# A fused expert FFN and binary layer: two more tiles transposed by DMA, and work moved between DVE, ACT and POOL

## Chip, cores and metric

The kernel runs on one core of a Trainium2 chip. The metric is the device time of one execution in microseconds; the time before is the median of three runs. The trace is of one profiled execution, and times in it count from the first instruction (the span's start).

## What is computed

2048 tokens with 512 features, in two layers with a residual each. Products go through TensorE with every float operand split into a high and a low part, so that fp32 accuracy is kept.

```python
def reference(x, itok, ctx, L0_ffn_weight, L0_ffn_bias):
    # _layernorm(x) = (x - mean) / sqrt(var + eps); xattn: Wg = Wu = Wd = ctx, (4, 512, 512)
    expert_ids = minimum(clip(itok, 0, 24999) // 6250, 3)
    for e in range(4):
        g = silu(einsum('bsd,fd->bsf', h, ctx[e]))
        u = einsum('bsd,fd->bsf', h, ctx[e])
        y = einsum('bsf,df->bsd', g * u, ctx[e])
        out = where(expert_ids == e, y, out)
    x = x + out                                   # h = _layernorm(x)
    bw = where(w >= 0, 1.0, -1.0) * mean(abs(w), axis=1)
    return x + (einsum('bsi,oi->bso', _layernorm(x), bw) + L0_ffn_bias)
```

## The kernel before

Tokens are sorted by expert at the start (on DVE and TensorE) and gathered into 16 tiles of 128 rows. A tile that holds tokens of two experts is worked on once for each, which gives 19 items (0 to 18) for the first layer; the second layer has 16 tiles (0 to 15) and runs five items behind (LAG = 5). The order on each engine is written out by hand; engines meet at semaphores only.

One iteration `body(i)` stands for item i on each engine.

- TensorE (L936): product1(i), 12 matmuls of 512 columns into ps_z (high part by ct_hi, high part by ct_lo, low part by ct_hi); product3_parts(i-6), 8 matmuls in f16; product2(i-1), 12 matmuls into ps_y; four transposes of gu(i).
- ACT (L453): silu(i), part_hi(i-5) (the high part of the second norm, L438), hT_hi(i+1) (L423, converts what the DMA transposed into f32r), norm1(i+2) (L398), part1_hi(i+2) (L417), gT_hi(i) (L430), norm2(i-4) (L451).
- DVE (L715): gate(i) (L706), two value loads of tile numbers (L226), part_lo(i-5) (L683), hT_lo(i+1) (L676), scale_normed(i-6) (L692, the product times alpha), part1_lo(i+2) (L669), stats1(i+3) (L643, L645), residual(i-1) (L657, adds ps_y to the tile), stats2(i-4) (L662, L664), the low part of gT (L649). In bodies 3 and 4 DVE also makes the f16 signs half_sign16 (L734), and in bodies 7 and 8 the f32r signs half_sign (L738).
- POOL (L357): the powers for the norms (L307, L310), the sum out_rows(i-6) (L341) and its scatter by indirect DMA (L346), add_bias(i-4) (L332).
- SP: two transposing DMAs per iteration, 128 x 1024 in f16: parts of the second norm of tile i-5 (L262, into partsT, two buffers) and parts1 of the first norm of item i+2 (L254, one buffer; its wait asks that the former item's hT_hi and hT_lo are made). Both come from one queue, in this order. For the first norm this way is used from item 7 on (FIRST_BY_DMA); items before are transposed by TensorE.

For the second norm tiles 0 to 12 go by DMA (BY_DMA = 13). Tiles 13, 14 and 15 are transposed by TensorE at the end (transpose2, L844), split by ACT and DVE, and multiplied in f32r by half_sign (product3, L902), where rs2 is applied only in the scaling afterwards (L699). Tile 15 hangs on the last item, whose product2 is done in two column halves into ps_warm and ps_half; its own product is done in halves too, DVE adds (L810), and POOL issues the last scatter (L378). In the early part, written out below L749 and L947, residual(1) on DVE stands behind stats1(5), and product3_parts(0) in body 6 stands ahead of product2(5).

Of the kernel before, what the change touches and what calls it, by code (L numbers as in the profile page):

```python
# [42 lines left out]
def xattn_ffn(nc, x, token_ids, ctx_t, weight, weight_t, bias, out):  # L43
# [5 lines left out]
    with ctx:  # L49
# [475 lines left out]
        def _(dve):  # L525
# [146 lines left out]
            def make_hT_lo(j):  # L672

                dve.wait_ge(s_parts1T, 16 * (j - FIRST_BY_DMA + 1))
                dve.wait_ge(s_z, j)
                v.tensor_copy(hT_lo[:], parts1T[:, D:]).then_inc(s_hT_lo, 1)  # L676

# [16 lines left out]
            def scale(j, ps=ps_m):  # L694

                dve.wait_ge(s_m, j + 1)
                at_least(dve, s_out, j)
                dve.wait_ge(s_rs2, j + 1)
                v.scalar_tensor_tensor(scaled[:], ps[:], rs2[:, j:j + 1], alpha2[:], ALU.mult, ALU.mult)\  # L699
                 .then_inc(s_scaled, 1)  # L700

# [13 lines left out]
            def body(i):  # L715

                if has(i, NI):
                    gate(i)
# [17 lines left out]
                if i in SIGNS_TAIL:  # L736
                    for k in SIGNS_TAIL[i]:
                        v.tensor_scalar(half_sign[:, k], wt_raw[:, k], 0.0, -0.5, ALU.is_lt, ALU.add)\  # L738
                         .then_inc(s_sign, 1)
# [278 lines left out]
```

## Times and profile before

| | us |
|---|---|
| median of 3 runs | 176.47 (176.38 to 177.12) |
| the profiled execution | 176.31 |
| its span, first to last instruction | 174.5 |
| PE busy | 160.7 (92%) |
| DVE busy | 132.3 (76%) |
| POOL busy | 106.6 (61%) |
| ACT busy | 89.0 (51%) |

The profiled execution's own time is 1.8 us longer than its span. The granted TensorE clock was 0.993 of full speed over the span. In the timeline a row is: start in us, duration in us, engine, line, operation, what is written and read, and, in brackets, how long the engine was idle ahead of it and what released it. A series of matmuls on one line shows the time of the group with its modelled end, which overlaps the next.

### The profile page before, as it was taken

How to read it: one execution, taken by the hardware profiler on the slowest of the kernel's cores; microseconds unless marked ns; L12 is line 12 of the kernel's file. 1: busy time of each engine (PE TensorE's matmuls, PEld its weight loads, DVE VectorE, ACT ScalarE, POOL GpSimd, SP SyncE). 2: the span in 40 equal slices, each digit the busy share in tenths (PEclk: the TensorE clock that was granted, in tenths of full speed). 3: DMA queues.
4: the chain of work that ended last, by engine and by line, in shares of the span. 5: the costliest groups of instructions: out<-in, count | busy, mean ns of one | idle time of the engine just before them, and what ended most of it. 6: DMA issues, size and time to landing. Idle time of an engine off the chain costs nothing.

```text
span 174.5 us, 2906 instructions
## 1 busy us (share of the span) xinstructions
PE 160.7 (92%) x767; PEld 115.9 (66%) x767; DVE 132.3 (76%) x266; ACT 89.0 (51%) x147; POOL 106.6 (61%) x156
## 2 busy tenths in 40 slices
PE   4998999989997899999979999999999999999940
PEld 1435787768885577685748586867768686878730
DVE  3989887994869696969696786969678887438780
ACT  5464696746373737190828365482756636322400
POOL 4176677882061656466676867677686874727682
PEclk9999999999999999999999999999999999999997
DMA  3949999842006361617061734436173435600113
GB/s 106 376 128 283 355 397 392 257 127 58 0 2 134 70 129 52 121 41 160 21 131 63 173 60 122 89 95 121 68 171 60 124 69 111 122 0 4 60 60 120
DMA packets 33102, 21.95 MB, mean 126 GB/s; under 512 B 27712, under 2 KB 27712, under 8 KB 33088
## 3 DMA queue, kind: packets, MB, share of 16 engines
q1 hardware_dynamic: 30528, 13.38, 31.7%
q0 software_dynamic: 2560, 8.39, 14.4%
q8 instruction: 7, 0.11, 0.4%
q14 instruction: 7, 0.06, 0.2%
HBM read 11.02 MB, written 4.20 MB: 87 GB/s over the span
## 4 chain that ended last, share of the span: by engine, by line
PE 50%; DVE 17%; DMA 10%; issue 7%; ACT 6%; DVEq 2%; POOL 2%; SPq 2%; POOLq 1%; ACTq 0%
PE ps_y L855 12%; PE ps_z L855 11%; PE ps_m L926 8%; DMA raw<-raw 7%; PE ps_z L862 5%; PE ps_y L862 5%; PE ps_gT L836 3%; DVE bn L643 2%; DMA xs<-in_x,token_of 2%; DVEq L226 2%; DVE xs L657 2%; ACT silu L409 2%; DVE raw L669 2%; DVE bn L662 2%; SPq L262 2%
## 5 line engine op out<-in xcount | busy, mean ns | idle before, releaser
L341 POOL TENSOR_TENSOR out_rows<-xs,scaled 128x512 f32<-128x512 f32 x15 | 22.4, 1493 | 18.0 <-issue 15.2
L451 ACT ACTIVATE h<-xs,mv 128x512 f32<-128x512 f32 x16 | 11.6, 723 | 33.3 <-DVE mv L664 33.0
L926 PE MATMUL ps_m<-raw 128*128 128x512 f16 x104 | 24.7, 380 | 2.9 <-DMA raw<-raw 2.9
L307 POOL TENSOR_SCALAR var<-mv 128x1 f32<-128x1 f32 x35 | 7.4, 212 | 27.6 <-DVE mv L664 23.7
L855 PE MATMUL ps_y<-ct_hi,gT_hi 128*128 x72 | 22.2, 431 | 0.8 <-DVE xs L657 0.7
L299 POOL DMA_INDIRECT xs<-in_x,token_of x16 | 16.9, 1058 | 9.3 <-DVE token_of L595 5.3
L310 POOL TENSOR_TENSOR rs<-var,minus_half 128x1 f32<-128x1 f32 x35 | 20.1, 574 | 2.9
L855 PE MATMUL ps_z<-ct_hi,hT_hi 128*128 x72 | 21.2, 415 | 0.3 <-ACT hT_hi L426 0.3
L926 PEld LDWEIGHTS ps_m<-raw 128*128 128x128 f16 x104 | 9.2, 98 | 16.1 <-issue 4.3
L862 PE MATMUL ps_y<-ct_hi,gT_lo 128*128 x72 | 19.9, 397 | 0.0
L855 PE MATMUL ps_z<-ct_lo,hT_hi 128*128 x72 | 19.9, 395 | 0.0
L862 PE MATMUL ps_z<-ct_hi,hT_lo 128*128 x72 | 19.8, 397 | 0.0
L855 PE MATMUL ps_y<-ct_lo,gT_hi 128*128 x72 | 19.6, 394 | 0.0
L430 ACT ACTIVATE gT_hi<-ps_gT 128x512 fp32r<-128x512 f32 x18 | 10.7, 596 | 17.4 <-PE ps_gT L836 17.4
L332 POOL TENSOR_TENSOR xs<-xs,bias_bc 128x512 f32<-128x512 f32 x15 | 19.1, 1277 | 0.0
L346 POOL DMA_INDIRECT out_rows_dram<-out_rows,token_of x15 | 16.1, 1076 | 4.3 <-POOL out_rows L341 4.3
L706 DVE SCALAR_TENSOR_TENSOR gu<-ps_z,minus_in_unit,silu 128x512 f32<-128x512 f32 x12 | 9.0, 751 | 10.7 <-ACT silu L409 10.7
L855 PEld LDWEIGHTS ps_y<-ct_hi,gT_hi 128*128 128x128 f32 x72 | 13.1, 189 | 5.3 <-issue 1.9
L855 PEld LDWEIGHTS ps_z<-ct_lo,hT_hi 128*128 128x128 f32 x72 | 13.5, 188 | 3.5 <-issue 0.4
L657 DVE TENSOR_TENSOR xs<-ps_y,xs 128x512 f32 (+1 forms) x18 | 12.4, 690 | 4.3 <-PE ps_y L862 3.4
L855 PEld LDWEIGHTS ps_y<-ct_lo,gT_hi 128*128 128x128 f32 x72 | 13.5, 188 | 3.2
L862 PEld LDWEIGHTS ps_z<-ct_hi,hT_lo 128*128 128x128 f32 x72 | 13.4, 188 | 3.2
(163 smaller groups left out, 302.3 us busy)
## 6 DMA issues: line engine op xcount, KB each, us to landing
raw<-in_ctx_t SPq DMA_DIRECT2D x4, 1024.0 KB, 7.5
w_raw<-in_weight SPq DMA_DIRECT2D x1, 1024.0 KB, 12.8
wt_raw<-in_weight_t SPq DMA_DIRECT2D x1, 1024.0 KB, 15.9
raw<-raw SPq DMA_TRANSPOSE x25, 3.1
xs<-in_x,token_of POOLq DMA_INDIRECT x16, 4.8
bias_bc<-in_bias SPq DMA_DIRECT2D x1, 256.0 KB, 16.9
alpha<-alpha_dram SPq DMA_DIRECT2D x1, 256.0 KB, 5.0
out_rows_dram<-out_rows,token_of POOLq DMA_INDIRECT x15, 3.0
```

Source lines behind the costliest of these rows:

```text
L299: pool.indirect_dma_start(out=xs[:, j * D:(j + 1) * D], out_offset=None, in_=x, in_offset=bass.IndirectOffsetOnAxis(ap=token_of[:, j:j + 1 ...
L310: g.tensor_tensor(rs[:, j:j + 1], var[:, j:j + 1], minus_half[:], ALU.pow).then_inc(s_rs, 1)
L332: g.tensor_tensor(tile_of(xs, j), tile_of(xs, j), bias_bc[:], ALU.add).then_inc(s_xb, 1)
L341: g.tensor_tensor(out_rows[half][:], tile_of(xs, j), scaled[:], ALU.add).then_inc(s_out, 1)
L346: pool.indirect_dma_start(out=out, out_offset=bass.IndirectOffsetOnAxis(ap=places, axis=0), in_=rows[:], in_offset=None).then_inc(s_scatte ...
L430: a.activation(hi[:], ps_gT[:], ACT.Copy).then_inc(s_gT_hi, 1)
L451: a.activation(h2[:], tile_of(xs, j), ACT.Identity, bias=mv2[:, j, 0:1], scale=-1.0).then_inc(s_h2, 1)
L657: v.tensor_tensor(tile_of(xs, tile), ps[:], tile_of(xs, tile), ALU.add).then_inc(s_x1, 1)
L706: v.scalar_tensor_tensor(gu[:], z_bank(i)[:], z_scale(i), silu[:], ALU.mult, ALU.mult)\
L855: last = t.matmul(ps[:, cols], hi[:, k * P:(k + 1) * P], block, start=(start and k == 0), stop=(stop and k == KD - 1))
L862: last = t.matmul(ps[:, cols], lo[:, k * P:(k + 1) * P], block, start=False, stop=(stop and k == KD - 1))
L926: last = t.matmul(ps_m[:], block, half_sign16[:, k], start=(part == 0 and k == 0), stop=(part == 1 and k == KD - 1))
```

## The change

1. BY_DMA becomes 15: the second norm's parts of tiles 13 and 14 are made like those of the tiles before (part_hi on ACT, part_lo on DVE, transposing DMA, product3_parts in f16). transpose2, make_h2T_hi and `scale` go. Tile 14's product goes to ps_y.
2. hT_hi and hT_lo become one buffer, converted by one ACT operation of 1024 columns; DVE's make_hT_lo goes.
3. The signs half_sign are made by ACT from half_sign16, two in body 10 and two in body 12, behind norm2; DVE makes none in bodies 7 and 8.
4. DVE's two value loads stand ahead of the gate in each body.
5. residual(1) stands ahead of stats1(5).
6. product3_parts(0) stands behind product2(5).
7. At the end DVE adds tile 14 to its rows in place, and POOL only scatters them. The numbers 14 and 15 in the code are LAST_TILE - 1 and LAST_TILE.

```diff
-BY_DMA = NT - 3
+BY_DMA = NT - 1
...
+        hT = sb("hT", [P, 2 * D], f32r)
+        hT_hi, hT_lo = hT[:, 0:D], hT[:, D:]
...
-        SIGNS_TAIL = {7: FIRST_HALF, 8: SECOND_HALF}
+        SIGNS_TAIL = {10: FIRST_HALF, 12: SECOND_HALF}
...
                 sp.wait_ge(s_hT_hi, j)
-                sp.wait_ge(s_hT_lo, j)
+                if j == FIRST_BY_DMA:
+                    sp.wait_ge(s_hT_lo, j)
...
-            for i in range(LAG, LAST_ITEM):
+            for i in range(LAG, LAG + BY_DMA):
...
             finish(LAST_TILE - 2, 1)
-            finish(LAST_TILE - 1, 0)
+            pool.wait_ge(s_out_14, 1)
+            scatter(tile_of(xs, LAST_TILE - 1), token_of[:, LAST_TILE - 1:LAST_TILE], 0)
...
-                    a.activation(hT_hi[:], parts1T[:, 0:D], ACT.Copy).then_inc(s_hT_hi, 1)
+                    a.activation(hT[:], parts1T, ACT.Copy).then_inc(s_hT_hi, 1)
...
             def norm2(j):
                 act.wait_ge(s_stats2, j + 1)
-                if j <= BY_DMA:
-                    at_least(act, s_part_lo, j)
-                else:
-                    act.wait_ge(s_h2T_ps, j - BY_DMA)
+                at_least(act, s_part_lo, j)
...
+                if i in SIGNS_TAIL:
+                    act.wait_ge(s_sign16, KD)
+                    for k in SIGNS_TAIL[i]:
+                        a.activation(half_sign[:, k], half_sign16[:, k], ACT.Copy).then_inc(s_sign, 1)
...
+            make_part_hi(LAST_TILE - 2)
             make_silu(LAST_ITEM)
             make_gT_hi(LAST_ITEM, hT_hi)
             norm2(LAST_TILE - 1)
-            make_h2T_hi(LAST_TILE - 2)
-            act.wait_ge(s_h2T_ps, LAST_TILE - BY_DMA)
-            a.activation(gT_hi[:], ps_h2T[:], ACT.Copy).then_inc(s_h2T_hi, 1)
+            make_part_hi(LAST_TILE - 1)
             norm2(LAST_TILE)
...
             def body(i):
+                next_tile = load(dve, item_tile, i + 3, NT - 1) if has(i + 3, NI) else None
+                prev_tile = load(dve, item_tile, i - 1, NT - 1) if has(i - 1, NI) else None
                 if has(i, NI):
                     gate(i)
-                next_tile = load(dve, item_tile, i + 3, NT - 1) if has(i + 3, NI) else None
-                prev_tile = load(dve, item_tile, i - 1, NT - 1) if has(i - 1, NI) else None
...
-                else:
-                    make_hT_lo(i + 1)
...
+            residual(1, tile_1)
             stats1(5, tile_5)
-            residual(1, tile_1)
...
+            make_part_lo(LAST_TILE - 2)
             gate(LAST_ITEM)
             residual(LAST_ITEM - 1, tile_17)
             stats2(LAST_TILE - 1)
             rest(hT_lo, ps_gT, hT_hi, s_gT_hi, s_gT_lo, LAST_ITEM)
             scale_normed(LAST_TILE - 3)
-            rest(h2T_lo, ps_h2T, h2T_hi, s_h2T_hi, s_h2T_lo, 0)
+            make_part_lo(LAST_TILE - 1)
...
-            rest(gT_lo, ps_h2T, gT_hi, s_h2T_hi, s_h2T_lo, 1)
             add_bias(LAST_TILE)
-            scale(LAST_TILE - 2)
-            rest(h2T_lo, ps_hT, h2T_hi, s_h2T_hi, s_h2T_lo, 2)
-            scale(LAST_TILE - 1, ps_y)
+            scale_normed(LAST_TILE - 2)
+            rest(h2T_lo, ps_hT, h2T_hi, s_h2T_hi, s_h2T_lo, 0)
+            dve.wait_ge(s_m, LAST_TILE)
+            v.tensor_tensor(silu[:], ps_y[:], alpha2[:], ALU.mult).then_inc(s_scaled, 1)
+            dve.wait_ge(s_scaled, LAST_TILE)
+            dve.wait_ge(s_xb, LAST_TILE)
+            v.tensor_tensor(tile_of(xs, LAST_TILE - 1), tile_of(xs, LAST_TILE - 1), silu[:], ALU.add)\
+             .then_inc(s_out_14, 1)
...
-                if has(i - LAG - 1, NT):
+                if i > LAG + 1:
                     product3_parts(i - LAG - 1)
                 product2(i - 1, expert[i - 1])
+                if i == LAG + 1:
+                    product3_parts(0)
...
             product1(LAST_ITEM, e_18)
-            transpose2(LAST_TILE - 2)
             product2(LAST_ITEM - 1, e_17)
...
-            transpose2(LAST_TILE - 1)
-            start_product3(LAST_TILE - 2)
-            product3(ps_m, h2T_hi, h2T_lo).then_inc(s_m, 1)
+            product3_parts(LAST_TILE - 2)
             pe.wait_ge(s_h2, NT)
             transpose(ps_hT, lambda b: h2[:, b * P:(b + 1) * P]).then_inc(s_h2T_ps, 1)
             pe.wait_ge(s_x1, LAST_ITEM)
-            pe.wait_ge(s_h2T_lo, LAST_TILE - BY_DMA)
-            product3(ps_y, gT_hi, gT_lo).then_inc(s_m, 1)
-            pe.wait_ge(s_h2T_lo, NT - BY_DMA)
+            product3_parts(LAST_TILE - 1, ps_y)
+            pe.wait_ge(s_sign, KD)
+            pe.wait_ge(s_h2T_lo, 1)
```

## Rows read from the trace of the kernel before

**Rows 1.** Busy by stretch: length, then PE, PEld, DVE, ACT, POOL, clock, DMA.
```profile
70.00:98.00 28.00, 27.00 (x123) 18.83 (x120) 23.30 (x42) 13.50 (x22) 17.68 (x23) 1.00 0.44 94
98.00:150.00 52.00, 51.73 (x242) 37.35 (x242) 39.79 (x72) 28.84 (x46) 36.88 (x47) 1.00 0.47 104
```
**Rows 2.** Timeline, the early waits of TensorE (residual(1), product2(2), product3(0)).
```profile
35.66 0.69 DVE L657 TENSOR_TENSOR xs<-ps_y,xs 128x512 f32 x1
...
36.49 1.17 PE L855 MATMUL ps_y<-ct_hi,gT_hi 128*128 x4 [0.66 <-DVE xs L657]
...
57.35 1.89 PE L926 MATMUL ps_m<-raw 128*128 128x512 f16 x8 [1.68 <-DMA raw<-raw]
```
**Rows 3.** Timeline, first matmuls of product1 for items 7, 17 and 18.
```profile
62.21 1.18 PE L855 MATMUL ps_z<-ct_hi,hT_hi 128*128 x4
...
142.01 1.17 PE L855 MATMUL ps_z<-ct_hi,hT_hi 128*128 x4
...
149.77 1.17 PE L855 MATMUL ps_z<-ct_hi,hT_hi 128*128 x4
```
**Rows 4.** Timeline of body 9 on ACT, DVE and POOL.
```profile
84.16 0.67 ACT L409 ACTIVATE silu<-ps_z,minus_in_unit 128x512 f32<-128x512 f32 x1
...
85.34 0.62 ACT L423 ACTIVATE hT_hi<-raw 128x512 fp32r<-128x512 f16 x1
...
86.21 0.75 DVE L683 SCALAR_TENSOR_TENSOR raw<-h,rs,raw 128x512 f16<-128x512 f32 x1 [0.60 <-issue]
86.69 0.72 ACT L417 ACTIVATE raw<-h,rs 128x512 f16<-128x512 f32 x1
...
87.81 0.74 DVE L669 SCALAR_TENSOR_TENSOR raw<-h,rs,raw 128x512 f16<-128x512 f32 x1
88.03 1.66 POOL L341 TENSOR_TENSOR out_rows<-xs,scaled 128x512 f32<-128x512 f32 x1 [1.42 <-issue]
...
88.47 0.69 DVE L643 BATCH_NORM_STATS2 bn<-xs 128x6 f32 x1
...
91.72 0.67 ACT L409 ACTIVATE silu<-ps_z,minus_in_unit 128x512 f32<-128x512 f32 x1
```
**Rows 5.** Timeline of body 7: POOL's sum, part1_lo, scatter, transposing DMA.
```profile
69.17 1.29 POOL L341 TENSOR_TENSOR out_rows<-xs,scaled 128x512 f32<-128x512 f32 x1 [1.42 <-DVE scaled L692]
69.37 1.64 DVE L669 SCALAR_TENSOR_TENSOR raw<-h,rs,raw 128x512 f16<-128x512 f32 x1 [0.28 <-ACT raw L417]
...
70.75 1.17 POOL L346 DMA_INDIRECT out_rows_dram<-out_rows,token_of  x1 [0.29 <-POOL out_rows L341]
...
71.08 1.23 SPq L254 DMA_TRANSPOSE raw<-raw  x1
```
**Rows 6.** Line L254, issue to landing: the one at 71.08, then all twelve.
```profile
DMA to landing us min/median/max: 4.6/4.6/4.6
...
DMA to landing us min/median/max: 3.0/3.1/4.8
```
**Rows 7.** Groups by line and form: the ACT operation with 1024 columns.
```profile
L485 ACT ACTIVATE iota_lane<-iota_row 128x1024 int16<-128x1024 int16 x1 | 1.0, 1039 | 0.0
```
**Rows 8.** Chain that ended last (start, us): tile 13's transposes, product3_parts(12).
```profile
152.81 0.44 PE ps_h2T L836 x4
...
156.47 1.73 PE ps_m L926 x8
```
**Rows 9.** Timeline of the end on DVE, PE and POOL.
```profile
161.25 0.42 DVE L791 TENSOR_TENSOR xs<-ps_half,xs 128x256 f32 x1 [0.53 <-PE ps_half L862]
...
163.19 0.65 PE L836 MATMUL ps_hT<-ident,h 128*128 128x128 f32 x4
...
167.32 1.62 DVE L810 TENSOR_TENSOR h<-xs,gu 128x256 f32<-128x256 f32 x1
167.38 1.27 POOL L341 TENSOR_TENSOR out_rows<-xs,scaled 128x512 f32<-128x512 f32 x1
...
170.21 0.96 POOL L346 DMA_INDIRECT out_rows_dram<-h,token_of  x1 [0.31 <-issue]
```

More of the change, by code:

```diff
@@ L131, in xattn_ffn @@
         h, h2 = sb("h", [P, D]), sb("h2", [P, D])
-        hT_hi, hT_lo = sb("hT_hi", [P, D], f32r), sb("hT_lo", [P, D], f32r)
+        hT = sb("hT", [P, 2 * D], f32r)
+        hT_hi, hT_lo = hT[:, 0:D], hT[:, D:]
         silu, gu = sb("silu", [P, D]), sb("gu", [P, D])
@@ L161, in xattn_ffn @@
         s_xb, s_xb_last, s_out_last = sem("s_xb"), sem("s_xb_last"), sem("s_out_last")
+        s_out_14 = sem("s_out_14")
         s_scattered = [sem("s_scattered0"), sem("s_scattered1")]
@@ L342, in finish @@
                 pool.wait_ge(s_out, j + 1)
-                scatter(out_rows[half], token_of[:, j:j + 1], half)
+                scatter(out_rows[half][:], token_of[:, j:j + 1], half)
             def scatter(rows, places, half):
@@ L347, in scatter @@
                     out=out, out_offset=bass.IndirectOffsetOnAxis(ap=places, axis=0),
-                    in_=rows[:], in_offset=None).then_inc(s_scattered[half], 16)
+                    in_=rows, in_offset=None).then_inc(s_scattered[half], 16)
             pool.wait_ge(s_token_of, 1)
@@ L375, in _ @@
             finish(LAST_TILE - 2, 1)
-            finish(LAST_TILE - 1, 0)
+            pool.wait_ge(s_out_14, 1)
+            scatter(tile_of(xs, LAST_TILE - 1), token_of[:, LAST_TILE - 1:LAST_TILE], 0)
             pool.wait_ge(s_out_last, 2)
-            scatter(h, token_of[:, LAST_TILE:], 1)
+            scatter(h[:], token_of[:, LAST_TILE:], 1)
         @block.scalar
@@ L670, in make_part1_lo @@
                                        ALU.mult, ALU.subtract).then_inc(s_part1_lo, 1)
[L672 to L676, printed above, removed]
             def make_part_lo(j):
@@ L692, in scale_normed @@
                 v.tensor_tensor(scaled[:], ps_m[:], alpha2[:], ALU.mult).then_inc(s_scaled, 1)
[L694 to L700, printed above, removed]
             def gate(i):
@@ L735, in body @@
                          .then_inc(s_sign16, 1)
[L736 to L739, printed above, removed]
                 if has(i + 3, NI):
@@ L883, in product1 @@
                         between()
-                    pe.wait_ge(s_hT_lo, i + 1)
+                    if i < FIRST_BY_DMA:
+                        pe.wait_ge(s_hT_lo, i + 1)
                     by_lo(z_bank(i), h_lo(i), expert).then_inc(s_z, 1)
@@ L909, in product3, with product3_parts @@
                 return last
[L911 to L917 removed]
+            def product3_parts(j, ps=ps_m):
                 if j == 0:
@@ L921, in product3_parts @@
                 pe.wait_ge(s_partsT[j % 2], 16 * (j // 2 + 1))
-                at_least(pe, s_scaled, j)
+                if j < LAST_TILE - 1:
+                    at_least(pe, s_scaled, j)
                 for part in range(2):
@@ L925, in product3_parts @@
                         block = partsT[j % 2][:, part * D + k * P:part * D + (k + 1) * P]
-                        last = t.matmul(ps_m[:], block, half_sign16[:, k], start=(part == 0 and k == 0),
+                        last = t.matmul(ps[:], block, half_sign16[:, k], start=(part == 0 and k == 0),
                                         stop=(part == 1 and k == KD - 1))
```

17 lines of the change are left out of this document (1 added, 16 removed).

## The prediction, made before the changed kernel was run

> **What bounds the kernel now.** I read the page first (span 174.5 us, PE busy for 92% of it), then the busy time by stretch, then the timeline of each stretch. In the stretch from 98 to 150 us PE is busy for 51.73 of 52 us and from 70 to 98 us for 27.0 of 28 us [rows 1]: an item costs TensorE 7.76 us there (the first matmuls of product1 for items 17 and 18 start at 142.01 and 149.77), and the twelve items from 7 to 18 start over 87.56 us, where 11 x 7.76 = 85.4 would do [rows 3]. So between items 7 and 18 only 2.2 us are lost. More is lost ahead of item 7: TensorE waits 0.66 us for residual(1) and 1.68 us for the transposed parts of tile 0 [rows 2].
>
> Beside TensorE a second cycle runs, which I call the ring: silu(i) on ACT, part_hi, hT, norm1, part1_hi on ACT, then part1_lo, stats1, residual, stats2 on DVE, then norm2 and silu(i+1) on ACT. In body 9 it takes 91.72 - 84.16 = 7.56 us [rows 4], less than TensorE's 7.76. Whatever makes it longer than 7.76 first eats the lead that silu has on TensorE's need and then stalls TensorE. In bodies 7 and 8, where DVE also makes signs, the ring is longer, and TensorE's 2.2 us go there. The question for this change is which of the two cycles is the longer one afterwards.
>
> **Front, bodies up to 6.** residual(1) moves ahead of stats1(5). It starts at 35.66 now, behind 0.9 us of stats1(5) (its operation is of the kind that takes 0.7 at 88.47 [rows 4], with its aggregation and dispatch), and product2(2) starts at 36.49, 0.66 of that idle [rows 2]. Without the wait it starts behind the transposes, at about 35.6 to 35.8. Gain 0.7 to 0.9, and every TensorE time up to item 6 moves with it. DVE's own list is not shorter here, but its value loads now run before the gate, while silu is waited for: in body 9 they hold DVE for 0.60 between gate and part_lo [rows 4]. I carry 0.95 us to silu(6).
>
> product3(0) goes behind product2(5). It waited 1.68 us for its DMA [rows 2]; product2(5) has its inputs by then and covers that. With the 0.9, product1(7) starts at 59.5 instead of 62.21 [rows 3], 2.7 earlier. Its price: DVE's scale(0) waits for product3(0), which now ends at 59.1. Behind that wait on DVE stand part1_lo(8), stats1(9), residual(5), stats2(2), and ACT's norm2 and silu(7) wait for them. I get scale(0) at 59.25, part1_lo(8) at 59.85, and with the 0.66 from part1_lo to stats1 and the 3.25 from stats1 to the next silu [rows 4] silu(7) at 63.75. TensorE gained 2.7 us, the ring less by what it waits here.
>
> **The ring after the change, the term that decides.** All times from the start of silu(i), with the rows of body 9 [rows 4].
> - DVE: the gate ends at 86.21 - 0.60 - 84.16 = 1.45. part_lo follows at once, at 1.37 instead of 2.05 (operations overlap by 0.08). From part_lo to part1_lo were 1.60 us; without the cast hT_lo (0.42, less its overlap: 0.33) they are 1.27. DVE would be ready for part1_lo at 2.64 instead of 3.65.
> - ACT: hT now has 1024 columns. With 512 it took 0.62; the one ACT operation of 1024 columns took 1.04 [rows 4, 7]. So norm1 and part1_hi come 0.42 later: part1_hi starts at 2.53 + 0.42 = 2.95 and ends at 3.67, and part1_lo can't start before 3.71. What DVE is relieved of (1.01 us) is lost on waiting for ACT.
> - POOL's sum out_rows starts 0.22 after part1_lo could have (88.03 against 87.81), so now at 2.86, ahead of part1_lo instead of behind it. In body 7 it was ahead too: the sum ran 69.17 to 70.46, part1_lo started at 69.37 and took 1.64 instead of 0.74, ending 0.55 after the sum [rows 5]. Now the sum ends at 2.86 + 1.29 = 4.15, part1_lo at 4.70, stats1 starts at 4.62, and silu(i+1) at 4.62 + 3.25 = 7.87.
> - The scatter is issued 0.29 after the sum, at 4.44, and the transposing DMA of parts1 at 4.78, 0.34 behind it. In body 7 the distance was 0.33 (70.75 and 71.08) and the DMA landed after 4.6 us instead of the median of 3.1 [rows 5, 6]. Landing at 4.78 + 4.6 = 9.4 is 1.5 after the next silu, where hT could start at 1.18. This holds ACT up by 0.3 to 0.5 and makes rings of 8.0 to 8.17.
>
> So the ring goes from 7.56 to between 7.87 and 8.17, by my choice 8.0 on average: longer than TensorE's 7.76. The Trainium skill (SBUF — State Buffer, Who interferes with whom) says that a DVE instruction with two SBUF inputs and a GpSimd instruction that reads SBUF exclude each other, and that issue order decides who waits. The stretched part1_lo agrees with it. Were there no such rule, this operation would end at 4.45 and the ring would be about 7.6, which is rival A.
>
> **Signs.** Bodies 7 and 8 lose two DVE operations each. I count no further gain, since the new ring already leaves them out. In bodies 10 and 12 ACT gets two each, behind norm2 and ahead of the next silu, in the ring. By the 0.62 of the like conversion, less overlap, two are 1.05 us, 2.1 in all. With silu ahead of need they would cost nothing; at the 0.72 of part1_hi [rows 4] each, without overlap, 2.9. I take 2.1.
>
> The Trainium skill (Perfetto Trace Analysis, Optimizing Scalar/DVE Operations) holds that work of which DVE has a fast mode is faster there, and that moving it to Scalar may pay if DVE is saturated. Here the cast takes 0.42 on DVE and 0.42 more on ACT, and DVE is busy for 39.79 of 52 us [rows 1], so by that page too the move has little to earn.
>
> **Sum up to item 18.** From silu(7) = 63.75: nine rings of 8.0 (72.0), body 16 with 7.05 (it has no stats1), signs 2.1: silu(17) = 144.9. The parts1 of item 18 are issued 4.85 after silu(16) = 137.85, land 4.65 later at 147.35, hT ends at about 148.5, product1(18) starts at 148.6. Old 149.77 [rows 3]: 1.2 earlier. TensorE's lead over the ring at item 7 is used up by about item 11, where it has to wait for the gate.
>
> **Tail.** The four transposes of tile 13 between product1(18) and product2(17) go: 0.44, of which I take 0.36 [rows 8], together 1.55 for product2(18). Tile 13's DMA is issued near 152.2 and has 7 us to land: hidden. Its part_hi stands ahead of silu(18) on ACT and needs POOL's rs2(13); I have it ending at 151.4, silu(18) starting at 151.5: no cost, but no slack (0 to 0.5). Tile 14's part_lo comes on DVE just ahead of the two halves of the last residual. POOL's add_bias(14) holds it to about 159.15. The second half used to wait 0.53 for TensorE [rows 9]; that and the 1.55 leave the last statistics, norm2(15) and tile 15's transposes 1.3 earlier, at 161.9 instead of 163.19 [rows 9]. Tile 14's DMA is issued at 159.2, lands after 3.1 at 162.3 (after 4.6 at 163.8, the range), so its product runs 162.5 to 164.3 (1.73 [rows 8]), and tile 15's, unchanged, 164.3 to 166.4.
>
> At the end DVE's half sum took 1.62 us from 167.32, because POOL's sum of tile 14 ran from 167.38 to 168.65; it should take 0.42, as the second did. Now DVE does tile 14's sum: two operations of 0.7, at 164.4 to 165.9, under tile 15's product. After that come half 1 (0.9) until 166.8 and half 2 until 167.9, which is 0.4 ahead of the last scatter, as now. POOL's scatter of tile 14 (from 166.0, 1.0 long) is through by then; the last scatter, at 170.21 now [rows 9], starts at 168.3. That is 1.9 us earlier. SP and its queue have nothing else to be passed.
>
> The profiled execution took 176.31 us (span 174.5 and 1.8 around it), the median of the three runs is 176.47. 176.31 - 1.9 = **174.4 us**.
>
> **Rivals.**
> - A, the ring stays at or under 7.76: if part1_lo isn't held by POOL (stats1 at 4.4) and the DMA lands in 3.1. Then TensorE runs without gaps from 59.5: product1(18) at 59.5 + 85.4 = 144.9, 4.9 earlier; with the tail's 0.7 176.31 - 5.6 = 170.7. Against it stands part1_lo of body 7 [rows 5], for it that most of these DMAs land in 3.1 [rows 6]. Chance 0.17.
> - B, the other side: the new ring is worse than 8.2. The mechanism is that of the transposing DMA behind the scatter, together with ACT's longer list: every late landing delays hT, so norm1, part1_hi, part1_lo and the next DMA. Closed, it is 4.8 to landing [rows 6], 2.53 from hT's start to part1_lo's by the list above, up to 1.35 for part1_lo behind POOL, and 0.08: 8.15 to 8.76 us. At 8.3 silu(17) is 2.7 later than in my sum, product1(18) at 151.3, and with the tail's 0.7 the time is 177.1. It decides from 8.2 on, where the time is that of now. If tile 14's DMA also lands after 4.6, 1.3 more. Chance 0.15.
> - C, nothing measurable: the ring at 8.15, or the signs at 2.9 and part_hi(13) late by 0.5, take the front's gain: 175.7 to 177. Chance 0.18.
> - My case: 0.5.
>
> **How the numbers follow.** Each 0.1 us of the ring is 1 us of time, and the bounds 7.87 and 8.17 give 173.1 and 176.1 for my own case, 172.7 to 175.8 with the tail's terms. A lies mostly at 170.5 to 172, so the range begins at 171.0 and leaves out some 0.1; it ends at 177.0, leaving out part of B. About 0.5% (0.9 us) is what a measurement of this kernel can tell from no change. Faster by more than that: A, and most of my case, 0.66; within: 0.18; slower: 0.16.
>
> **What would show it.** Right: part1_lo at 0.95 to 1.35 us instead of 0.74 in most bodies, DVE waiting there for ACT's part1_hi; hT at 1.04; silu to silu near 8.0, 9.1 behind bodies 10 and 12; product1(7) near 59.5 and product1(18) near 148.6; no idle before product3(0); the half sums L810 both at 0.42. Wrong: silu starts 7.76 apart with no idle on PE (A), or hT waiting on its DMA for over 0.6 us in every body (B). What would break the sum most is a ring in which the order of POOL's sum and part1_lo falls out differently.

## The result, and the profile after

The changed kernel takes 174.01 us (median of 4 runs, 173.98 to 174.51), the kernel before beside it 176.52 (176.38 to 177.12): a ratio of 0.9848, 95% interval 0.981 to 0.9887. Measured a second time, again beside the kernel before, the same kernel had 173.76 against 175.18, 0.9911 (0.9882 to 0.994). So it is faster by 0.9 to 1.5%. The forecast was 174.4 us.

| | before | after |
|---|---|---|
| profiled execution, us | 176.31 | 174.51 |
| span, us | 174.5 | 172.8 |
| DVE busy, us | 132.3 | 123.5 |
| ACT busy, us | 89.0 | 96.0 |
| PE busy, us | 160.7 | 161.1 |
| product1 of item 7 starts, us | 62.21 | 59.65 |
| product1 of item 18 starts, us | 149.77 | 149.42 |
| last scatter starts, us | 170.21 | 168.47 |

The table already holds the story: TensorE reaches item 7 2.6 us earlier, gives 2.2 of it back by item 18, and the end is 1.4 us shorter. Busy time by stretch, the answer to [rows 1] (length, then PE, PEld, DVE, ACT, POOL, clock, DMA):

```profile
70.00:98.00 28.00, 28.00 (x129) 19.76 (x129) 18.91 (x35) 16.77 (x26) 19.05 (x25) 1.00 0.49 104
98.00:150.00 52.00, 50.00 (x226) 34.84 (x225) 36.47 (x62) 31.37 (x47) 34.00 (x43) 1.00 0.45 94
```

From 70 to 98 us TensorE has no gap any more, from 98 to 150 it now idles for 2.0 us, where it idled for 0.3. The timeline of bodies 7 and 8 on ACT, DVE, POOL and the queue shows the ring, the answer to [rows 4, 5]:

```profile
64.08 0.67 ACT L413 ACTIVATE silu<-ps_z,minus_in_unit 128x512 f32<-128x512 f32 x1
...
66.94 1.29 POOL L344 TENSOR_TENSOR out_rows<-xs,scaled 128x512 f32<-128x512 f32 x1
67.04 0.72 ACT L421 ACTIVATE raw<-h,rs 128x512 f16<-128x512 f32 x1
...
67.80 0.98 DVE L667 SCALAR_TENSOR_TENSOR raw<-h,rs,raw 128x512 f16<-128x512 f32 x1 [0.94 <-ACT raw L421]
68.51 1.18 POOL L349 DMA_INDIRECT out_rows_dram<-out_rows,token_of  x1 [0.29 <-POOL out_rows L344]
...
68.84 1.23 SPq L257 DMA_TRANSPOSE raw<-raw  x1
...
71.93 0.67 ACT L413 ACTIVATE silu<-ps_z,minus_in_unit 128x512 f32<-128x512 f32 x1
...
73.41 1.06 ACT L427 ACTIVATE hT<-raw 128x1024 fp32r<-128x1024 f16 x1 [0.20 <-DMA raw<-raw]
74.87 1.28 POOL L344 TENSOR_TENSOR out_rows<-xs,scaled 128x512 f32<-128x512 f32 x1
...
75.95 0.75 DVE L667 SCALAR_TENSOR_TENSOR raw<-h,rs,raw 128x512 f16<-128x512 f32 x1 [1.21 <-ACT raw L421]
```

In body 7 POOL's sum starts 2.86 us after silu and ends at 68.23; part1_lo starts at 67.80 and ends at 68.78, 0.55 after it. silu to silu is 7.85 us. The transposing DMA is issued 0.33 behind the scatter and lands late, so ACT's hT of body 8 has to wait for it, 1.48 after silu instead of 1.18. part1_lo then starts only 0.20 before the sum ends (75.95 and 76.15) and takes 0.75, as if alone. Line L257 from issue to landing, over its twelve (min, median, max), the answer to [rows 6]:

```profile
DMA to landing us min/median/max: 3.0/4.6/5.6
```

Who waits (us in total, times, longest): DVE's part1_lo (L667) for ACT's part1_hi (L421), and ACT's hT (L427) for the landings:

```profile
DVE raw L667 <- ACT raw L421: 13.4, 11, 2.3
...
ACT hT L427 <- DMA raw<-raw: 2.9, 7, 1.2
```

Before, part1_lo waited for ACT 3 times, 1.2 us in all. DVE's list became shorter, and DVE waits for ACT instead. The signs of body 10, in the timeline on ACT: the two operations stand between norm2 and silu(11), which starts 9.45 us after silu(10) at 87.82.

```profile
95.60 0.72 ACT L447 ACTIVATE h<-xs,mv 128x512 f32<-128x512 f32 x1 [2.87 <-DVE mv L662]
...
96.23 1.14 ACT L469 ACTIVATE half_sign<-raw 128x512 fp32r<-128x512 f16 x2
...
97.27 0.67 ACT L413 ACTIVATE silu<-ps_z,minus_in_unit 128x512 f32<-128x512 f32 x1
```

The end, the answer to [rows 9]: DVE sums tile 14 (L781, L784), both half sums of tile 15 (L793) take 0.42, and POOL's last scatter waits for DVE only.

```profile
165.07 0.69 DVE L781 TENSOR_TENSOR silu<-ps_y,alpha 128x512 f32<-128x512 f32 x1 [0.55 <-PE ps_y L900]
...
165.79 0.69 DVE L784 TENSOR_TENSOR xs<-xs,silu 128x512 f32<-128x512 f32 x1
...
166.88 0.96 POOL L349 DMA_INDIRECT out_rows_dram<-xs,token_of  x1 [0.30 <-issue]
166.92 0.42 DVE L793 TENSOR_TENSOR h<-xs,gu 128x256 f32<-128x256 f32 x1
...
167.77 0.42 DVE L793 TENSOR_TENSOR h<-xs,gu 128x256 f32<-128x256 f32 x1
168.47 0.96 POOL L349 DMA_INDIRECT out_rows_dram<-h,token_of  x1 [0.62 <-DVE h L793]
```

### The profile page after: what moved, and what is told of

Same layout as the page of the kernel before. It is cut to its first block, busy times and chain, and to the rows that moved or that the text cites. A ratio compares the mean times of both kernels' runs of the same rounds, so it can differ in the third digit from the quotient of the medians.

```text
span 172.8 us, 2860 instructions
## 1 busy us (share of the span) xinstructions
PE 161.1 (93%) x759; PEld 113.9 (66%) x759; DVE 123.5 (72%) x251; ACT 96.0 (56%) x151; POOL 107.7 (62%) x155
## 4 chain that ended last, share of the span: by engine, by line
PE 35%; DMA 23%; ACT 13%; DVE 13%; issue 8%; POOL 4%; ACTq 1%; POOLq 1%; DVEq 0%; SPq 0%
DMA raw<-raw 19%; PE ps_z L833 9%; PE ps_y L833 9%; PE ps_y L840 4%; PE ps_z L840 4%; DVE raw L667 4%; ACT raw L421 4%; ACT h L402 4%; ACT hT L427 2%; DMA xs<-in_x,token_of 2%; PE ps_m L900 2%; PE ps_hT L819 2%; PE ps_gT L819 2%; DVE bn L660 2%; DVE xs L655 2%
## 5 line engine op out<-in xcount | busy, mean ns | idle before, releaser
L310 POOL TENSOR_SCALAR var<-mv 128x1 f32<-128x1 f32 x35 | 10.8, 310 | 35.8 <-DVE mv L662 31.9
L900 PE MATMUL ps_m<-raw 128*128 128x512 f16 x112 | 26.6, 380 | 0.0
L833 PE MATMUL ps_z<-ct_hi,hT 128*128 x72 | 21.3, 417 | 1.9 <-ACT hT L427 1.4
L344 POOL TENSOR_TENSOR out_rows<-xs,scaled 128x512 f32<-128x512 f32 x14 | 18.9, 1351 | 6.6 <-issue 4.6
L833 PE MATMUL ps_z<-ct_lo,hT 128*128 x72 | 19.9, 396 | 0.0
L840 PE MATMUL ps_z<-ct_hi,hT 128*128 x72 | 19.8, 397 | 0.0
L667 DVE SCALAR_TENSOR_TENSOR raw<-h,rs,raw 128x512 f16<-128x512 f32 x12 | 9.9, 823 | 13.4 <-ACT raw L421 13.4
L900 PEld LDWEIGHTS ps_m<-raw 128*128 128x128 f16 x112 | 9.9, 98 | 13.3 <-issue 1.9
L349 POOL DMA_INDIRECT out_rows_dram<-out_rows,token_of x14 | 15.6, 1118 | 4.0 <-POOL out_rows L344 4.0
L833 PEld LDWEIGHTS ps_z<-ct_hi,hT 128*128 128x128 f32 x72 | 12.3, 188 | 5.5 <-issue 4.0
L833 PEld LDWEIGHTS ps_z<-ct_lo,hT 128*128 128x128 f32 x72 | 13.5, 188 | 3.5 <-issue 0.4
L840 PEld LDWEIGHTS ps_z<-ct_hi,hT 128*128 128x128 f32 x72 | 13.4, 188 | 3.2
```

What stands on the lines that cost most here:

```text
L310: g.tensor_scalar(var[:, j:j + 1], mv[:, j, 1:2], EPS, unit ** -2, ALU.add, ALU.mult)\
L344: g.tensor_tensor(out_rows[half][:], tile_of(xs, j), scaled[:], ALU.add).then_inc(s_out, 1)
L349: pool.indirect_dma_start(out=out, out_offset=bass.IndirectOffsetOnAxis(ap=places, axis=0), in_=rows, in_offset=None).then_inc(s_scattered ...
L667: v.scalar_tensor_tensor(parts1[:, D:], h[:], rs1[:, j:j + 1], parts1[:, 0:D], ALU.mult, ALU.subtract).then_inc(s_part1_lo, 1)
L833: last = t.matmul(ps[:, cols], hi[:, k * P:(k + 1) * P], block, start=(start and k == 0), stop=(stop and k == KD - 1))
L840: last = t.matmul(ps[:, cols], lo[:, k * P:(k + 1) * P], block, start=False, stop=(stop and k == KD - 1))
```

## The experiments

Theory R is that of the prediction: from body 7 to 16 the ring from silu to silu sets the pace, and it is made of ACT's list, POOL's sum against part1_lo, and the transposing DMA against the scatter. Rivals: L, the length of ACT's list alone; T, TensorE's own work. The versions were timed in three groups, on different chips, each beside the kernel before, which took 175.88, 175.18 and 176.43 us there. Ratios are to the kernel before in the same group, so ratios, not times, are compared across groups. "Ring" is silu to silu in a body without signs and with stats1. All 14 profiles show TensorE at a granted clock of 0.988 to 0.998, so the clock is no rival here.

| kernel | median us | ratio (95%) | ring us | item 18 starts |
|---|---|---|---|---|
| changed | 174.01 | 0.9848 (0.981 to 0.9887) | 7.85 to 7.96 | 149.42 |
| changed, second time | 173.76 | 0.9911 (0.9882 to 0.994) | 7.84 to 8.00 | 150.38 |
| hT split again | 177.05 | 1.0076 (1.0049 to 1.0102) | 8.26 | 151.27 |
| sum after part1_lo | 171.55 | 0.9744 (0.9719 to 0.9768) | 7.73 | 145.80 |
| signs ahead of norm2 | 172.24 | 0.9787 (0.9753 to 0.9821) | 7.9 | 146.88 |
| loads behind the gate | 178.84 | 1.0154 (1.013 to 1.0179) | 8.54 | 153.69 |
| both: sum after, signs ahead | 170.09 | 0.9707 (0.9672 to 0.9741) | 7.70 | 144.79 |
| product3(0) ahead | 173.02 | 0.9874 (0.9834 to 0.9913) | 7.9 | 148.04 |
| POOL sums tile 14 | 174.69 | 0.9973 (0.9954 to 0.9992) | 7.9 | 148.53 |
| residual(1) behind | 174.50 | 0.9915 (0.9888 to 0.9941) | 7.9 | 149.38 |
| both, product3(0) ahead | 171.97 | 0.9749 (0.9732 to 0.9766) | 7.76 | 146.75 |
| old tail | 175.49 | 0.9949 (0.993 to 0.9967) | 7.9 | 148.73 |
| scatter after part1_lo | 172.53 | 0.9779 (0.9761 to 0.9797) | 7.87 | 147.63 |

### hT split again

```diff
-                    a.activation(hT[:], parts1T, ACT.Copy).then_inc(s_hT_hi, 1)
+                    a.activation(hT_hi, parts1T[:, 0:D], ACT.Copy).then_inc(s_hT_hi, 1)
...
+                else:
+                    make_hT_lo(i + 1)
```

> The changed kernel, but hT is converted in two halves again: the high part by ACT (512 columns), the low part by DVE. Theory R (the ring silu to silu, with POOL's sum ahead of part1_lo and the transposing DMA behind the scatter, sets the pace from body 7 to 16): ACT is 0.42 us quicker, but DVE's scale and so POOL's sum come 0.33 later, so part1_lo is held by the sum to about 5.0 us after silu and the ring is 8.2 instead of 7.95: about 176 to 177 us. Rival L (only the length of ACT's list sets the ring): ring 7.5, TensorE without gaps, 170 to 171 us. Rival T (TensorE's own work sets the time): 174.0, no change.

The waits for hT_lo on the queue and on TensorE are back with it. 177.05 us, ratio 1.0076: slower than the kernel before. ACT's list is 0.42 us shorter and the ring is 8.26 us. The timeline of its body 8 shows why:

```profile
72.43 0.67 ACT L412 ACTIVATE silu<-ps_z,minus_in_unit 128x512 f32<-128x512 f32 x1
...
75.70 1.29 POOL L343 TENSOR_TENSOR out_rows<-xs,scaled 128x512 f32<-128x512 f32 x1 [0.33 <-issue]
76.28 1.25 DVE L666 SCALAR_TENSOR_TENSOR raw<-h,rs,raw 128x512 f16<-128x512 f32 x1 [0.71 <-ACT raw L420]
```

The sum starts 3.27 us after silu instead of 2.9, just ahead of part1_lo, and holds it to 77.53. L and T fall. In this order of sum and part1_lo, the one conversion on ACT pays by letting the sum start earlier. Whether it would still pay with the sum behind part1_lo was not run.

### POOL's sum after part1_lo

```diff
                 if has(i - LAG - 1, NT):
+                    if FIRST_BY_DMA <= i + 2 < NI:
+                        pool.wait_ge(s_part1_lo, i + 2 - FIRST_BY_DMA + 1)
                     finish(i - LAG - 1, half)
```

> The changed kernel with one wait more: in bodies 6 to 16 POOL starts its sum of a tile only when DVE has made part1_lo. Nothing else is moved. Theory R: part1_lo takes 0.74 and starts when ACT's part1_hi is there, the transposing DMA is issued ahead of the scatter and lands after 3.1 us, the ring falls to 7.6, under TensorE's 7.76; product1(18) starts near 145 instead of 149.4, 170 us in all. Rival L (ACT's list alone): the ring stays at 7.9, 174. Rival T: 174.

171.55 us, ratio 0.9744. Timeline of body 9, then the landings of L257 in this kernel:

```profile
79.43 0.67 ACT L415 ACTIVATE silu<-ps_z,minus_in_unit 128x512 f32<-128x512 f32 x1
80.81 0.91 DVE L677 SCALAR_TENSOR_TENSOR raw<-h,rs,raw 128x512 f16<-128x512 f32 x1
...
83.25 0.75 DVE L669 SCALAR_TENSOR_TENSOR raw<-h,rs,raw 128x512 f16<-128x512 f32 x1 [0.92 <-ACT raw L423]
84.06 1.23 SPq L257 DMA_TRANSPOSE raw<-raw  x1
84.07 1.29 POOL L344 TENSOR_TENSOR out_rows<-xs,scaled 128x512 f32<-128x512 f32 x1 [1.67 <-DVE raw L669]
85.66 1.04 POOL L349 DMA_INDIRECT out_rows_dram<-out_rows,token_of  x1 [0.29 <-POOL out_rows L344]
87.16 0.67 ACT L415 ACTIVATE silu<-ps_z,minus_in_unit 128x512 f32<-128x512 f32 x1
```
```profile
DMA to landing us min/median/max: 3.0/3.0/3.1
```

A wait more makes the kernel faster: part1_lo takes 0.75, all twelve landings 3.0 to 3.1, the ring is 7.73, just below TensorE's 7.76. R expected 170, and 1.5 are missing. TensorE still lost 0.8 us behind the second pair of signs: the ring of 7.73 instead of 7.6 (part_lo, now beside POOL's add_bias, takes 0.91) leaves less lead to cover them. Another 0.5 is at the end, where product1(18) to the last scatter takes 19.52 us instead of 19.05: ACT's part_hi(13) waits 1.40 for POOL's rs2(13) and holds silu(18), and TensorE waits 0.47 for the gate. The rest, 0.2, is not accounted for.

### Signs ahead of norm2

```diff
+                if i in SIGNS_TAIL:
+                    act.wait_ge(s_sign16, KD)
...
                 if has(i - LAG + 1, NT):
                     norm2(i - LAG + 1)
...
-                if i in SIGNS_TAIL:
-                    act.wait_ge(s_sign16, KD)
...
```

> The changed kernel with ACT's two sign operations of bodies 10 and 12 ahead of norm2, where ACT waits 2.8 us for DVE's statistics, instead of behind it. Theory R: the two rings of 8.9 us become 7.95, and the time falls by 2.0, to 172.0. Rival T: nothing hangs on ACT there, 174.0.

172.24 us, ratio 0.9787. On ACT's timeline the signs now stand where ACT waited, and the idle time ahead of norm2 shrinks from 2.9 to 1.8:

```profile
87.71 0.67 ACT L413 ACTIVATE silu<-ps_z,minus_in_unit 128x512 f32<-128x512 f32 x1
...
92.54 1.14 ACT L465 ACTIVATE half_sign<-raw 128x512 fp32r<-128x512 f16 x2
95.48 0.72 ACT L447 ACTIVATE h<-xs,mv 128x512 f32<-128x512 f32 x1 [1.80 <-DVE mv L662]
96.11 0.67 ACT L413 ACTIVATE silu<-ps_z,minus_in_unit 128x512 f32<-128x512 f32 x1
```

silu(10) to silu(11) is 8.40 instead of 9.45 us, silu(12) to silu(13) 7.95 instead of 9.00. Product1(18) starts at 146.88, 2.5 earlier, but not all of that is the signs: body 16 is 1.0 shorter because the landing of 5.6 us in body 15 is missing, as it is in other versions that leave the signs alone. Against one of them, "POOL sums tile 14" (148.53), the signs are worth 1.65. By the ratios the gain is 0.6 to 1.2%, between 1.1 and 2.2 us; it holds the 2.0 of R and not the 0 of T.

### Loads behind the gate

```diff
-                next_tile = load(...)
-                prev_tile = load(...)
                 if has(i, NI):
                     gate(i)
+                next_tile = load(...)
+                prev_tile = load(...)
```

> The changed kernel with DVE's two value loads behind the gate again. Theory R: DVE's part_lo and scale come 0.6 us later; DVE would still be ready for part1_lo before ACT, but POOL's sum starts 0.6 later and now holds part1_lo to about 5.3 us after silu: ring 8.5, 179 us. Rival L: DVE waits 1.2 us for ACT in each body, which hides the 0.6: 174.0.

178.84 us, ratio 1.0154. The clearest case against reading slack off an engine: DVE waits about 1.2 us for ACT in each body of the changed kernel (13.4 us in 11 waits, above), yet 0.60 us more on DVE makes each ring 0.6 us longer. Its body 9:

```profile
81.11 0.67 ACT L413 ACTIVATE silu<-ps_z,minus_in_unit 128x512 f32<-128x512 f32 x1
83.17 0.75 DVE L675 SCALAR_TENSOR_TENSOR raw<-h,rs,raw 128x512 f16<-128x512 f32 x1 [0.60 <-issue]
84.65 1.29 POOL L344 TENSOR_TENSOR out_rows<-xs,scaled 128x512 f32<-128x512 f32 x1 [1.10 <-issue]
85.18 1.31 DVE L667 SCALAR_TENSOR_TENSOR raw<-h,rs,raw 128x512 f16<-128x512 f32 x1 [0.66 <-ACT raw L421]
...
89.66 0.67 ACT L413 ACTIVATE silu<-ps_z,minus_in_unit 128x512 f32<-128x512 f32 x1
```

DVE's delay moves POOL's sum to 84.65, and POOL holds part1_lo until 86.49. The path read from these rows is DVE, POOL, DVE. The loads behind the gate with POOL's sum behind part1_lo, which would test the path by itself, were not run.

### The changed kernel again, and both improvements

> The changed kernel as it is, timed beside the next ones on the same chip. Both theories: 0.985 of the kernel before, 173.2 to 174.0 us.

0.9911, where the first measurement gave 0.9848; the median, 173.76, lies where it was expected. Its six times spread from 173.38 to 175.50. The profiled execution is the slowest of them; in it product1(2) already starts 0.9 us later than in the first profile (26.32 against 25.43), while the landings are much the same (4.6 in the median, 5.7 in body 15). What differs at the start was not looked into.

The version "both" has the two edits together:

```diff
                 if has(i - LAG - 1, NT):
+                    if FIRST_BY_DMA <= i + 2 < NI:
+                        pool.wait_ge(s_part1_lo, i + 2 - FIRST_BY_DMA + 1)
                     finish(i - LAG - 1, half)
...
+                if i in SIGNS_TAIL:
+                    act.wait_ge(s_sign16, KD)
...
                     norm2(i - LAG + 1)
```

> The changed kernel with both: POOL's sum waits for part1_lo, and ACT's signs stand ahead of norm2. Theory R: in the run with the wait alone TensorE still lost 0.8 us once, between items 12 and 13, behind the second pair of signs; that goes, and TensorE runs without a gap from item 7 to 18 (7.76 an item), so the two gains (about 1.7 and 1.0 by their medians) don't add up: 0.8 less than with the wait alone, 170.7. Rival T: the sum of both single gains, 2.7 below the changed kernel.

170.09 us, ratio 0.9707: the fastest version, 3.7 us below the changed kernel beside it, where R had 3.1 and T 2.7. By the medians, then, neither sum is confirmed. The traces side with R: product1(18) starts 3.6 us earlier with the wait alone, 2.5 with the signs alone and 4.6 with both. Busy time between the first matmuls of items 7 and 18, of this kernel:

```profile
59.40:144.80 85.40, 85.40 (x400) 61.78 (x398) 64.08 (x109) 53.44 (x79) 59.45 (x76) 1.00 0.45 102
```

and of the changed one:

```profile
59.60:149.40 89.80, 87.80 (x399) 61.89 (x398) 63.24 (x109) 53.23 (x80) 60.89 (x76) 1.00 0.46 97
```

TensorE's eleven items take 85.4 us, the 11 x 7.76 of the prediction, with no gap. That is rival A, reached by taking away what R named.

### product3(0) ahead of product2(5) again

```diff
-                if i > LAG + 1:
+                if i > LAG:
                     product3_parts(i - LAG - 1)
                 product2(i - 1, expert[i - 1])
-                if i == LAG + 1:
-                    product3_parts(0)
```

> The changed kernel with product3(0) ahead of product2(5) again. Theory R: TensorE waits 1.5 us more in body 6, but DVE's scale(0) comes 1.5 earlier, and the ring, which decides from about item 10 on, starts from the same silu(7) within 0.3: the time of the changed kernel, within 0.4. Rival T (TensorE's own work sets the time): 1.5 slower.

173.02 us, ratio 0.9874 against 0.9911 beside it: not slower, and rather faster, by 0.7 us where at most 0.4 was expected, though the intervals overlap. T's 1.5 us are excluded. DVE's scale(0) stands at 58.30 in the timeline of this kernel and at 59.56 in that of the changed one, where it waited 1.56 for TensorE; silu(6) to silu(7) is 7.91 instead of 8.37. silu(7) still starts at 64.06, as in the changed kernel (64.08), since this profile was 0.4 us late by product1(6) already. The rest of the difference up to item 18 lies in landings: body 16 takes 6.95 instead of 8.02. The changed kernel's rows:

```profile
57.56 1.90 PE L900 MATMUL ps_m<-raw 128*128 128x512 f16 x8
...
59.56 0.69 DVE L684 TENSOR_TENSOR scaled<-ps_m,alpha 128x512 f32<-128x512 f32 x1 [1.56 <-PE ps_m L900]
```

### The same in the version that TensorE bounds

```diff
-                if i > LAG + 1:
+                if i > LAG:
                     product3_parts(i - LAG - 1)
...
-                if i == LAG + 1:
-                    product3_parts(0)
```

> The version with POOL's wait and the signs ahead of norm2 (170.1 us, TensorE-bound from item 7 on), with product3(0) ahead of product2(5) again. Theory R: here TensorE is the bound, so its wait in body 6 counts in full: 0.8 slower, 170.9. In the ring-bound changed kernel the same edit was no loss. Rival (the place of product3(0) never matters, or always helps when ahead): 169.4 to 170.1.

171.97 us, ratio 0.9749 (0.9732 to 0.9766), where "both", in another group, has 0.9707 (0.9672 to 0.9741): 0.4% or 0.7 us slower, with intervals that overlap a little. By the traces it is more: product1(7) starts 9.50 us after product1(6) instead of 7.77, and product1(18) at 146.75 instead of 144.79. product3(0) waited 1.59 us for its DMA here, 0.66 in the version above, from which I had taken the 0.8. So R was right in direction, and by the traces 1.2 us too small:

```profile
56.52 1.89 PE L902 MATMUL ps_m<-raw 128*128 128x512 f16 x8 [1.59 <-DMA raw<-raw]
```

From item 7 on TensorE has no gap, so what it waits in body 6 is never made up. The same edit costs where TensorE decides, and costs nothing where the ring does.

### POOL sums tile 14

```diff
-            pool.wait_ge(s_out_14, 1)
-            scatter(tile_of(xs, LAST_TILE - 1), ...)
+            finish(LAST_TILE - 1, 0)
...
-            v.tensor_tensor(silu[:], ps_y[:], alpha2[:], ALU.mult).then_inc(s_scaled, 1)
+            dve.wait_ge(s_out, LAST_TILE - 1)
+            v.tensor_tensor(scaled[:], ps_y[:], alpha2[:], ALU.mult).then_inc(s_scaled, 1)
-            dve.wait_ge(s_scaled, LAST_TILE)
-            dve.wait_ge(s_xb, LAST_TILE)
-            v.tensor_tensor(tile_of(xs, LAST_TILE - 1), tile_of(xs, LAST_TILE - 1), silu[:], ALU.add)\
-             .then_inc(s_out_14, 1)
```

> The changed kernel, but tile 14's sum is made by POOL again, from DVE's scaled rows. Both theories: POOL sums at 166.6 to 167.9, which holds DVE's second half sum of tile 15, and scatters until 169.2; the last scatter starts at 169.5 instead of 168.5: 1.0 slower. If what counted at the end was not POOL's chain but TensorE: no change.

174.69 us, ratio 0.9973, 0.9 us slower than the changed kernel beside it. Its end in the timeline:

```profile
165.72 1.28 POOL L344 TENSOR_TENSOR out_rows<-xs,scaled 128x512 f32<-128x512 f32 x1
165.74 1.55 DVE L789 TENSOR_TENSOR h<-xs,gu 128x256 f32<-128x256 f32 x1
...
168.56 0.96 POOL L349 DMA_INDIRECT out_rows_dram<-h,token_of  x1 [0.30 <-issue]
```

From product1(18) (148.53) to the last scatter are 20.03 us, in the changed kernel 19.05: the 1.0 expected. DVE's half sum is held by POOL here as it was before; only it was the first half, not the second as expected.

### The old tail with all else changed

The edit takes back parts 1 and 7 of the change; the code behind the last body is that of the kernel before.

```diff
-BY_DMA = NT - 1
+BY_DMA = NT - 3
...
-            pool.wait_ge(s_out_14, 1)
-            scatter(tile_of(xs, LAST_TILE - 1), token_of[:, LAST_TILE - 1:LAST_TILE], 0)
+            finish(LAST_TILE - 1, 0)
...
+            transpose2(LAST_TILE - 2)
...
+            transpose2(LAST_TILE - 1)
+            start_product3(LAST_TILE - 2)
+            product3(ps_m, h2T_hi, h2T_lo).then_inc(s_m, 1)
```

> The kernel before with everything of the change but its tail: tiles 13 and 14 still transposed by TensorE, POOL sums tile 14. Both theories: up to item 18 as the changed kernel. From product1(18) to the last scatter the kernel before took 20.4 us, the changed one 19.05: 1.4 slower than the changed kernel, so almost as slow as the kernel before.

175.49 us, ratio 0.9949. From product1(18) (148.73) to the last scatter (169.17) are 20.44 us, exactly those of the kernel before. So of the change's gain the tail is the larger part: 1.4 us of 1.7 in the span. By the ratio it is 0.4 to 1.0%.

### residual(1) behind stats1(5) again

```diff
-            residual(1, tile_1)
             stats1(5, tile_5)
+            residual(1, tile_1)
```

> The changed kernel with residual(1) behind stats1(5) again. Theory R: TensorE's waits ahead of product2(2) come back (0.7 to 0.9), silu(6) and with it the whole ring start that much later: 0.8 slower than the changed kernel. Rival: TensorE has slack by item 6, no change.

174.50 us, ratio 0.9915. Inconclusive as a time: it lies beside 0.9848 and 0.9911 of the changed kernel. In the traces the wait is back, product1(4) starts at 39.86 instead of 38.97, and silu(16) at 138.73 instead of 137.91, the 0.8 expected. At item 18 both stand at 149.4, because in the changed kernel's profile hT waited 1.25 in body 16 for the landing of 5.6 us.

### Only the scatter after part1_lo

```diff
                 pool.wait_ge(s_out, j + 1)
+                at_least(pool, s_part1_lo, part1)
                 scatter(out_rows[half][:], token_of[:, j:j + 1], half)
```

Here part1 is the number of part1_lo that the body makes.

> The changed kernel, in which only POOL's scatter waits for part1_lo (not the sum): the sum still stands ahead of part1_lo and can hold it, but the scatter is issued at about the same time as the transposing DMA or behind it. It parts the two prices of the ring. If the late landing is most of it: landings of 3.1, hT never waits for its DMA, rings of 7.87 or less, 0.9 faster than the changed kernel. If it is POOL holding part1_lo: no change.

172.53 us, ratio 0.9779, 1.2 to 2.3 us below the changed kernel where 0.9 was expected. All landings but the first take 3.0 to 3.1 us, no later hT waits, the ring is 7.87 in nearly every body without signs, and part1_lo takes 0.95 to 1.0 from body 7 on, as POOL still holds it:

```profile
80.29 0.67 ACT L414 ACTIVATE silu<-ps_z,minus_in_unit 128x512 f32<-128x512 f32 x1
...
83.16 1.29 POOL L344 TENSOR_TENSOR out_rows<-xs,scaled 128x512 f32<-128x512 f32 x1
84.00 0.99 DVE L668 SCALAR_TENSOR_TENSOR raw<-h,rs,raw 128x512 f16<-128x512 f32 x1 [0.98 <-ACT raw L422]
85.05 1.23 SPq L257 DMA_TRANSPOSE raw<-raw  x1
85.78 1.04 POOL L350 DMA_INDIRECT out_rows_dram<-out_rows,token_of  x1 [1.34 <-DVE raw L668]
88.15 0.67 ACT L414 ACTIVATE silu<-ps_z,minus_in_unit 128x512 f32<-128x512 f32 x1
```

So the two prices of the ring are apart: the late landing (gone here, ratio 0.9779) and the hold of part1_lo (gone too with the sum behind it, 0.9744). Which is larger depends on what is counted. From silu(7) to silu(17) the changed kernel takes 81.85 us, or 80.76 in the version with residual(1) behind, which has no landing of 5.6; this one takes 79.79, and the one with the sum behind part1_lo 78.10. So on the ring the landings cost 1.0 to 2.1 us and the hold 1.7. Of the hold only part shows in the time, since a ring of 7.73 is already below TensorE's 7.76 and the end is 0.4 longer there.

## Why the prediction was right, point by point

- **Result**: 174.01 against 174.4 forecast, and 1.5% (0.9% the second time) against 1.1%. By the trace the last scatter starts at 168.47, forecast 168.3. That the sum comes out within 0.2 us is in part luck: silu(16) was as forecast (137.91 against 137.85), then body 16 took 1.0 more, and the end 0.65 less, than the sum had.
- **Front**: right. Product1(7) at 59.65 (59.5), DVE's scale(0) at 59.56 (59.25), silu(7) at 64.08 (63.75). That product3(0) behind product2(5) pays for TensorE and costs the ring was right in sign, and the two runs with it ahead show both sides: silu(6) to silu(7) 0.46 us shorter, and 2 us lost where TensorE is the bound.
- **The ring**: right. The sum starts 2.86 after silu (2.86), part1_lo ends 0.55 after the sum (0.55), hT takes 1.06 (1.04), the landing of parts1 behind the scatter 4.6 in the median (4.6). The rings of bodies 7 to 9 are 7.85, 7.93 and 7.96; I took 8.0 and the bounds 7.87 to 8.17. Of the two bounds the lower was nearer. The upper one added the late hT to a ring that already held part1_lo, and the two mostly don't fall into the same body: a late hT moves part1_lo towards the end of the sum. In bodies 7, 11 and 13 hT is on time, part1_lo takes 0.98 to 1.00 and the ring is 7.85 to 7.87; in the others hT waits and part1_lo takes 0.75 to 0.84. So 0.95 to 1.35 "in most bodies", which I named as a sign of being right, did not come; the mean is 0.82.
- **Signs**: each pair 1.04 us on ACT (forecast 1.05), in the ring as said. silu to silu was 9.45 in body 10 and 9.00 in body 12, where 9.1 was forecast for both; in body 10 hT waited 0.64 for a landing of 5.0 us.
- **Body 16**: this step missed. I gave it 7.05 us for want of stats1; it took 145.93 - 137.91 = 8.02, because the DMA issued in body 15 landed after 5.6 us, above all that [rows 6] shows. silu(17) came 1.0 later than forecast and product1(18) at 149.42 instead of 148.6. The path to product1(18) was another one too. I had it wait for hT(18), which was ready at 148.17; it was hT(17) that came late, held product1(17), and TensorE's own work brought product1(18) 7.79 later:

```profile
140.43 1.06 ACT L427 ACTIVATE hT<-raw 128x1024 fp32r<-128x1024 f16 x1 [1.25 <-DMA raw<-raw]
141.63 1.20 PE L833 MATMUL ps_z<-ct_hi,hT 128*128 x4 [0.95 <-ACT hT L427]
```

The second profile of the changed kernel has 8.12 in body 16 (a landing of 5.7). Ten of the eleven other versions have 6.76 to 7.37, near the 7.05, also the one that differs from the changed kernel only in the last lines (7.06, a landing of 4.6). Why this one landing is so late stays open.

- **Tail**: right in kind, 0.65 too dear. From product1(18) to the last scatter I had 19.7, it took 19.05; before it was 20.44. Tile 15's transposes started at 162.50 (forecast 161.9) and tile 14's product at 163.15, 0.14 behind the landing of its DMA at 163.01, so the DMA did hold it, as forecast, but only by 0.16: where the DMA lands earlier, in the version with the scatter after part1_lo, the product follows the transposes by 0.49 instead of 0.65. From its start to tile 15's product are 1.53 us where I had 1.8, and the rest of the 0.65 is spread over the steps before and after. Tile 13's part_hi (152.41 to 153.13, 0.54 of waiting for POOL's rs2) held silu(18), which starts 3.61 behind product1(18) instead of 3.07, and cost nothing, because TensorE was busy with product2(17) until 155.09.
- **Rivals**: A did not happen, and "both" shows what it would have taken: 144.79 for product1(18), I had 144.9. B's place was right (splitting hT, or the loads behind the gate, gives rings of 8.26 and 8.54 and a kernel slower than before: 1.0076 and 1.0154), only not for this change. C (175.7 to 177) did not happen either, but the second measurement comes near: 0.9%, with the interval's near end at 0.6%, where I had set 0.5% as the limit of "nothing measurable".

The Trainium skill (SBUF — State Buffer, Who interferes with whom) says that issue order decides who blocks, where a DVE instruction with two SBUF inputs meets a GpSimd instruction that reads SBUF. The traces agree both ways: part1_lo takes 0.75 ahead of the sum or clear of it, and up to 1.76 when it starts just behind the sum's start, and in the kernel before, where part1_lo came first, it was the sum that took 1.66 instead of 1.29 [rows 4].

## What to carry to other kernels

Where several engines hand work round in a cycle, compare the cycle's length with the bound engine's work per item, and follow it through every engine: an engine that waits (DVE here, 1.2 us a body) can still have no slack, if what it triggers (POOL's sum) comes back to hold it. Look at what an operation made earlier will collide with; a wait that puts the collision off the cycle gained 1.0 to 1.7% here, where shortening DVE's list by 1.0 us a body left a longer ring than before. And put moved work in front of the longest wait of its new engine, not behind it: for two pairs of sign operations that was 1.1 to 2.2 us.

## What was not expected of the hardware

- How sharply the order of scatter and transposing DMA (the one of parts1) counts. Over all 14 profiles, from item 8 on: issued 0.3 to 0.5 us behind the scatter it lands after 4.4 to 5.7 us; 0.7 behind after 4.6 (one case); 0.8 to 0.9 behind after 3.4 to 3.5; 1.4 to 1.6 behind after 3.0; and 0.7 to 1.6 ahead of the scatter after 3.0 to 3.3, but once, in the kernel before, after 3.96. The run that moved the scatter alone shows that the scatter does it; what in the transfers makes the narrow window bad stays open. A near scatter is not the only thing that can: in the version "both, product3(0) ahead" three transposing DMAs of the second norm took 4.1 to 4.6 us with every scatter at least 3.8 us away.
- The spread of those late landings between bodies, 4.5, 4.6, 5.0 and 5.6 for much the same distance, repeats between the two profiles of the changed kernel (4.5, 4.6, 5.0 in bodies 7 to 9, 5.6 and 5.7 in body 15), while the version that differs only in its last lines has 4.6, 4.7, 4.9 and 4.6. It was not followed up.
